# A graph softmax scanned forward in column blocks beside its gathers, with one exchange joined at node level, and a rebuilt second norm

## The edit

The second graph's columns are gathered straight into `big_g`, without slots and copies, with one semaphore for each of six blocks of 47, 47, 47, 47, 75 and 18 columns. VectorE scans a block when it has landed: the destination's term, a running maximum, and the sums, which are scaled by exp(old maximum - new maximum) as the maximum moves, so there is only a forward pass. ScalarE takes the exponentials of blocks 0 to 3 at the end of feed-forward blocks 1 to 4, the others after the feed-forward. An extra gather (before column 40) brings the first destination's row of each partition, found by a count of the nodes that end before it. One exchange over the partitions gives each partition's carried maximum and sums; matrix products put them on the node that they belong to, and they are joined with the node's own after the gather by node. The sums are stored block by block, all behind the gathers. In the second norm, statistics come in parts of 8 and 17 tiles, ScalarE applies them, VectorE copies the transposed rows from PSUM to where the feed-forward reads them, and the attention vectors are folded into the projection's weights. Four of the slots for the experts' rows of the final sum are given up (18 to 14).

```diff
+    GAT_BLOCKS = (47, 47, 47, 47, 75)
+    GAT_W = max(GAT_BLOCKS)
+    ENDS = [sum(GAT_BLOCKS[:k + 1]) for k in range(len(GAT_BLOCKS))] + [C2]
+    COLS = 1 + HEADS + CH + HEADS
...
-            gather_all(C2G, SLOTS, gat_slot, src_sorted, gat_dram, S["gat_free"], gat_in)
-            pool.wait_ge(S["sums_ready"], 1)
-            pool.dma_start(sums_dram.rearrange("(p c) r -> p (c r)", p=P), GT[:, 0:C2, :].rearrange("p c r -> p (c r)")).then_inc(S["sums_sent"], 16)
-            pool.wait_ge(S["sums_sent"], 16)
+            for k in range(C2):
+                if k == FIRST_AT:
+                    pool.wait_ge(S["first_ready"], 1)
+                    pool.indirect_dma_start(first_row[:, :], None, gat_dram,
+                                            bass.IndirectOffsetOnAxis(ap=first_i[:, 0:1], axis=0)).then_inc(first_in, 16)
+                pool.indirect_dma_start(GT[:, k, :], None, gat_dram,
+                                        bass.IndirectOffsetOnAxis(ap=src_sorted[:, k:k + 1], axis=0)).then_inc(gat_in[sum(k >= end for end in ENDS)], 16)
+            sums_rows = sums_dram.rearrange("(p c) r -> p c r", p=P)
+            for k, end in enumerate(ENDS):
+                begin = ENDS[k - 1] if k else 0
+                pool.wait_ge(S["sums_ready"], k + 1)
+                pool.dma_start(sums_rows[:, begin:end, :].rearrange("p c r -> p (c r)"),
+                               GT[:, begin:end, :].rearrange("p c r -> p (c r)")).then_inc(S["sums_sent"], 16)
+            pool.wait_ge(S["sums_sent"], 16 * len(ENDS))
...
+        def ln_b_act(act):
+            def apply(t):
+                if t >= T5:
+                    act.wait_ge(S["xn_T_b"], t - T5 + 1)
+                nc.scalar.activation(xn[:, t % T5, :], xs[:, t, :], ACT.Identity, scale=rstd[:, 3, t:t + 1],
+                                     bias=mv[:, t, 0:1]).then_inc(S["xn_ready_b"], 1)
+            def take(t):
+                act.wait_ge(S["proj_mm_b"], t + 1)
+                nc.scalar.activation(GT[:, t, :], projected_b(t), ACT.Copy).then_inc(S["proj_taken_b"], 1)
+            taken = 0
+            for n, tiles in enumerate(LN_PARTS):
+                act.wait_ge(S["var_b"], n + 1)
+                nc.scalar.activation(rstd[:, 1, tiles[0]:tiles[-1] + 1], rstd[:, 0, tiles[0]:tiles[-1] + 1], ACT.Sqrt).then_inc(S["std_b"], 1)
+                act.wait_ge(S["scale_b"], n + 1)
+                for t in tiles:
+                    apply(t)
+                    while n and taken <= t - TAKE_LAG:
+                        take(taken)
+                        taken += 1
+            for t in range(taken, NT):
+                take(t)
...
+            def exponentials(nth, view):
+                act.wait_ge(S["exp_in"], nth)
+                nc.scalar.activation(view, view, ACT.Exp).then_inc(S["exp_out"], 1)
...
+                exponentials(i, ex_e[:, :, 0:GAT_BLOCKS[0]])
+            block_act(NBLK - 1, False)
             all_before = NBLK * EX * TB
             for e in range(EX + 1):
                 if e < EX:
                     hidden(P, e, (NBLK * EX + e) * KH, all_before - TB if e == 0 else all_before + e - 1)
                 if e:
                     rows(1, e - 1, all_before + e - 1, (NBLK * (EX // 2) + (e - 1) // 2) * 16)
+            for k in range(NBLK - 2, len(ENDS)):
+                exponentials(k + 1, ex_e[:, :, 0:ENDS[k] - ENDS[k - 1]])
+            exponentials(len(ENDS) + 1, x_exp)
+            for n, tiles in enumerate((range(0, 20), range(20, NT))):
+                act.wait_ge(S["carry_mm"], n + 1)
+                nc.scalar.activation(node_carry[:, tiles[0]:tiles[-1] + 1, :],
+                                     bank[n][:, 0:len(tiles) * COLS].rearrange("p (t c) -> p t c", c=COLS), ACT.Copy).then_inc(S["carry_copied"], 1)
+            exponentials(len(ENDS) + 2, node_exp[:, :, 0:2 * HEADS])
...
+        def ln_b_pe(pe):
+            def transpose(t):
+                pe.wait_ge(S["xn_ready_b"], t + 1)
+                if t >= 4:
+                    pe.wait_ge(S["xT_done"], t - 3)
+                    last = nc.tensor.transpose(turned_b(t)[:, k * P:(k + 1) * P], xn[:, t % T5, k * P:(k + 1) * P], ident[:, :])
+                last.then_inc(S["xn_T_b"], 1)
+            def project(t):
+                pe.wait_ge(S["xT_done"], t + 1)
+                if t >= 4:
+                    pe.wait_ge(S["proj_taken_b"], t - 3)
+                    last = nc.tensor.matmul(projected_b(t), xT[:, k, t * P:(t + 1) * P], wgat_sb[:, k, :], start=(k == 0), stop=(k == KD - 1))
+                last.then_inc(S["proj_mm_b"], 1)
+            for t in range(NT + 2):
+                if t < NT:
+                    transpose(t)
+                if t > 1:
+                    project(t - 2)
+            pe.wait_ge(S["proj_taken_b"], NT)
...
+            pe.wait_ge(S["before_ready"], NT)
+            for t in range(NT):
+                last = nc.tensor.matmul(bank[4][:, 0:1], before[:, t, :], ones16[:, :], start=(t == 0), stop=(t == NT - 1))
+            last.then_inc(S["first_mm"], 1)
+            pe.wait_ge(S["first_copied"], 1)
+            nc.tensor.matmul(bank[5][0:P - 1, 0:1], ident[:, 1:P], first_f[:, 0:1], start=True, stop=True).then_inc(S["first_mm"], 1)
+            pe.wait_ge(S["first_copied"], 2)
...
-            exchanges = ((HEADS, 0), (HEADS, 0), (HEADS, 1), (NS, 0))
-            def exchange(q):
-                k, shift = exchanges[q]
-                pe.wait_ge(S["cols_ready"], q + 1)
-                nc.tensor.transpose(bank[6][0:k, 0:P], edge_cols[:, 0, 0:k], ident[:, :])
-                nc.tensor.transpose(bank[6][0:k, P:2 * P], edge_cols[:, 1, 0:k], ident[:, :]).then_inc(S["cols_T"], 1)
-                pe.wait_ge(S["across_ready"], q + 1)
-                nc.tensor.transpose(bank[7][:, 0:k], across[0:k, 2, shift:shift + P], ident[0:k, 0:k]).then_inc(S["across_T"], 1)
-            def exchange_between(e):
-                if e in (2, 3):
-                    pe.wait_ge(S["down_taken"], TB + ((NBLK - 1) * EX + e - 1) * TB)
-                    for q in (range(3) if e == 2 else (3,)):
-                        exchange(q)
-                    pe.wait_ge(S["carried"], 3 if e == 2 else 4)
-            block_pe(NBLK - 1, exchange_between)
...
+            pe.wait_ge(S["cols_ready"], 1)
+            for n in range(3):
+                last = nc.tensor.transpose(bank[6][0:NS, n * P:(n + 1) * P], edge_cols[:, n, :], ident[:, :])
+            last.then_inc(S["cols_T"], 1)
+            pe.wait_ge(S["across_ready"], 1)
+            nc.tensor.transpose(bank[7][:, 0:NS], x_max[:, 0:P], ident[0:NS, 0:NS])
+            nc.tensor.transpose(bank[7][:, NS:2 * NS], x_sum[:, 0:P], ident[0:NS, 0:NS]).then_inc(S["across_T"], 1)
+            pe.wait_ge(S["carried"], 1)
+            pe.wait_ge(S["to_node_ready"], NT)
+            for n, tiles in enumerate((range(0, 20), range(20, NT))):
+                for t in tiles:
+                    last = nc.tensor.matmul(bank[n][:, (t - tiles[0]) * COLS:(t - tiles[0] + 1) * COLS], to_node[:, t, :], carry[:, :],
+                                            start=True, stop=True)
+                last.then_inc(S["carry_mm"], 1)
...
+            wide = gate[:, :, :].rearrange("p e t -> p (e t)")[:, 0:KD * CH].rearrange("p (k c) -> p k c", k=KD)
+            for a in range(2):
+                steps.done(V.tensor_tensor(wide, wgat_sb[:, :, 0:CH], att_b[:, a, :].unsqueeze(1).to_broadcast([P, KD, CH]), ALU.mult))
+                steps.done(V.tensor_reduce(wgat_sb[:, :, CH + a * HEADS:CH + (a + 1) * HEADS],
+                                           wide.rearrange("p k (h e) -> p k h e", e=EX), AX, ALU.add))
...
-            statistics("b")
-            apply_turn(0, "b", False)
-            with dve.Fori(1, NT // T5) as i:
-                apply_turn(i, "b", True)
-            for u in range(T5):
...
-                    V.tensor_copy(GT[:, ds(i * SLOTS + u, 1), :].rearrange("p a r -> p (a r)"), gat_slot[:, u, :]).then_inc(S["gat_free"], 1)
-            dve.wait_ge(S["gat_free"], SLOTS + C2G)
...
+            for n, tiles in enumerate(LN_PARTS):
+                part_of = slice(tiles[0], tiles[-1] + 1)
+                for t in tiles:
+                    steps.mark(V.bn_stats(stats[:, t, :], xs[:, t, :]))
+                steps.wait()
+                for t in tiles:
+                    steps.mark(V.bn_aggr(mv[:, t, :], stats[:, t, :]))
+                steps.wait()
+                inverse_deviation(rstd[:, :, part_of], mv[:, part_of, 1], "b", n + 1)
+                V.scalar_tensor_tensor(mv[:, part_of, 0], mv[:, part_of, 0], -1.0, rstd[:, 3, part_of], ALU.mult, ALU.mult).then_inc(S["scale_b"], 1)
+            for t in range(NT):
+                dve.wait_ge(S["xn_T_b"], t + 1)
+                V.tensor_copy(xT[:, :, t * P:(t + 1) * P], turned_b(t).rearrange("p (k n) -> p k n", k=KD)).then_inc(S["xT_done"], 1)
+            for t in range(NT):
```

(166 more changed lines are left out.)

149 lines of the change are left out of this document (38 added, 111 removed).

## What the kernel has to compute

```python
x = x + gnn(layernorm(x), W, bias, src, dst, edge_weight)   # 3125 nodes x 256, 53125 edges
x = x + ffn(layernorm(x)[None], ...)[0]
# in ffn: M = 3125 nodes, HEADS = EXPERTS = 4, 32768 edges and one loop per node
h = (x_flat @ W_gat).reshape(M, HEADS, NUM_EXPERTS)
a_src = (h * att_src).sum(-1)
a_dst = (h * att_dst).sum(-1)
e = leaky_relu(a_src[src] + a_dst[dst], negative_slope=0.2)
e_max = segment_max(e, dst, num_segments=M)
ee = exp(e - e_max[dst])
denom = segment_sum(ee, dst, num_segments=M)
alpha = ee / (denom[dst] + 1e-16)
agg = segment_sum(h[src] * alpha[:, :, None], dst, num_segments=M).reshape(M, 16) + b_gat
scores = layernorm(agg, ln_gamma, ln_beta).reshape(M, HEADS, NUM_EXPERTS).mean(1)
topk_s, topk_i = top_k(scores, 2)
w = softmax(topk_s, axis=-1)
for ei in range(4):
    g = where(topk_i == ei, w, 0.0).sum(-1)
    hh = gelu(x @ W1[ei] + b1[ei])          # 256 -> 512
    out = out + g[..., None] * (hh @ W2[ei] + b2[ei])
```

## The kernel as it stood

| What | Before |
|---|---|
| Median of 3 runs (lowest to highest) | 1442.27 us (1442.24 to 1443.84) |
| The profiled execution's own time | 1441.58 us |
| Its span | 1439.8 us |
| Mean granted TensorE clock | 0.817 |
| Busy: PE, DVE, ACT, POOL | 1037.5, 889.1, 760.7, 740.2 us |

### One profiled run, no edit

One profiled execution on the slowest core, in us unless ns is written; L12 is line 12 of the kernel. 1 busy time (PEld: TensorE's weight loads), 2 busy tenths in 40 slices (PEclk: granted clock), 3 DMA queues, 4 the chain that ended last, 5 costly groups with the idle time before them and its releaser, 6 DMA issues. The chain is left out here.

```text
span 1439.8 us, 21992 instructions
## 1 busy us (share of the span) xinstructions
PE 1037.5 (72%) x4298; PEld 692.0 (48%) x4298; DVE 889.1 (62%) x2754; ACT 760.7 (53%) x1863; POOL 740.2 (51%) x803
## 2 busy tenths in 40 slices
PE   1568898578899887776667759999999980047244
PEld 0345555356667664443333356766766750036122
DVE  7999886777877777877877662111111111586187
ACT  4477999647767767999889523233233230012010
POOL 1140000657777777777777503777777777200600
PEclk9988889667866777989999857999999995578555
DMA  4020000435555543333333530212212210003381
GB/s 127 18 78 1 0 0 0 128 104 189 192 169 192 177 162 103 105 105 102 106 104 104 87 117 13 54 45 48 54 39 54 53 40 10 4 15 129 112 300 62
DMA packets 72676, 126.09 MB, mean 88 GB/s; under 512 B 20612, under 2 KB 51138, under 8 KB 72514
## 3 DMA queue, kind: packets, MB, share of 16 engines
q0 software_dynamic: 31088, 64.94, 17.1%
q1 hardware_dynamic: 38412, 57.59, 11.8%
q10 hardware_dynamic: 3142, 3.20, 0.7%
HBM read 102.18 MB, written 23.49 MB: 87 GB/s over the span
## 5 line engine op out<-in xcount | busy, mean ns | idle before, releaser
L500 POOL DMA_INDIRECT big_m<-h_rows,region x440 | 421.3, 957 | 295.5 <-issue 211.3
L927 PE MATMUL bank<-big_m 128*128 128x256 f32 x880 | 329.2, 497 | 125.5 <-DMA big_m<-h_rows,region 92.0
L500 POOL DMA_INDIRECT gat_slot<-gat_rows,src_sorted x282 | 266.1, 944 | 150.8 <-issue 80.5
L927 PEld LDWEIGHTS bank<-big_m 128*128 128x128 f32 x880 | 185.0, 240 | 244.9 <-DVE xs L1322 110.7
L1322 DVE TENSOR_TENSOR xs<-xs,bank 128x256 f32 x440 | 182.5, 415 | 122.2 <-PE bank L927 97.5
L1444 DVE COPY big_g<-gat_slot 128x24 f32 x282 | 55.8, 198 | 303.9 <-DMA gat_slot<-gat_rows,src_sorted 303.1
L1001 PE MATMUL bank<-big_w,big_h 128*128 128x256 f32 x800 | 185.2, 392 | 4.3 <-ACT big_y L732 3.7
L992 PE MATMUL bank<-big_t,big_w 128*128 (+2 forms) x448 | 177.7, 552 | 0.7 <-ACT big_g L579 0.7
L1001 PEld LDWEIGHTS bank<-big_w,big_h 128*128 128x128 f32 x800 | 157.3, 197 | 34.7 <-issue 12.2
L723 ACT ACTIVATE big_h<-bank,b_sb 128x512 f32<-128x512 f32 (+1 forms) x112 | 71.3, 641 | 100.6 <-PE bank L992 99.6
L992 PEld LDWEIGHTS bank<-big_t,big_w 128*128 128x128 f32 x448 | 81.3, 192 | 86.4 <-issue 85.1
(11 more groups left out here) (310 smaller groups left out, 1483.4 us busy)
## 6 DMA issues: line engine op xcount, KB each, us to landing
big_t<-gat_key_rows SPq DMA_DIRECT2D x24, 768.0 KB, 4.8
expert_rows<-big_y SPq DMA_DIRECT2D x24, 512.0 KB, 3.0
big_m<-h_rows,region POOLq DMA_INDIRECT x440, 2.8
big_w<-expert_rows SPq DMA_DIRECT2D x11, 512.0 KB, 6.2
gat_slot<-gat_rows,src_sorted POOLq DMA_INDIRECT x282, 2.4
big_w<-in_L_ffn_W SPq DMA_DIRECT2D x8, 512.0 KB, 7.6
big_h<-expert_rows SPq DMA_DIRECT2D x8, 512.0 KB, 4.8
gat_sums<-big_g POOLq DMA_DIRECT2D x1, 3372.0 KB, 10.6
```

What stands on the lines that cost most here:

```text
L500: pool.indirect_dma_start(rows[:, k % slots, :], None, table, bass.IndirectOffsetOnAxis(ap=numbers[:, k:k + 1], axis=0)).then_inc(landed[k ...
L927: nc.tensor.matmul(agg_bank(u), S1[:, u, :], msgs[:, u, :], start=True, stop=True).then_inc(S["slots_free"], 1)
```

## Timing with the edit

Change in run time: -4.7%.

The changed kernel takes 1373.61 us (median of 4 runs, 1371.45 to 1375.83), against 1442.26 us before: ratio 0.9525, with a 95% interval of 0.9512 to 0.9538. The profiled execution, the slowest of the four, took 1375.83 us; its span is 1373.8 us, 66.0 us less than before.

A forecast was written before the change was run, and what follows sets the result against it. Bound: the serial path of column gathers, scans, exchanges, store and node gathers. 1442.3 - 80 (overlap) + 5 (join) - 3 (second norm) = 1364 us, range 1350 to 1379.

The forecast's parts named there:

- the serial path of gathers, scans, store and gathers by node: Second graph: column gathers every 1.25 us, then scans, exchanges and store; overlapping them starts node gathers near 1250, minus 80 us.
- TensorE's stall of 95.2 us: TensorE's wait for the exchanges: it goes too, but the output has to wait for the gates anyway.
- Some 11 us from the last gather to the last store: Last gather lands near 1239, 18 columns remain, estimated 7 us, and the last store goes out near 1247.
- 4 us for the store: Last store of sums: small, with earlier parts queued ahead, it takes some 4 us where the whole took 10.9.
- Plus 5 us for the join: After the node gathers: node-level join, one more exponential and some ten instructions, plus 5 us.
- The second norm starts the gathers 6 us earlier: Second norm: starting after 8 tiles, with the attention product folded into the weights, starts the gathers 6 us earlier.
- only 3 us arrive: Of the second norm's 6 us, 3 count, as the last two blocks' exponentials wait for the feed-forward, ending near 1225.
- The gather pace stays at 1.25 us: Column gathers on GpSimd: expected to keep their pace of 1.25 us each.
- the way to a time above 1442 us: Activation engine's exponential waits and a slowed gather stream delay each other by over 78 us: 1450 us; slower, chance 0.03.

## Afterwards

### Why the forecast came near in its sum and missed one term

The main cause of the measured gain is that the softmax scans of the second graph moved beside the gathers of its columns. Before, 83.85 us lay between the start of the last column gather and the store of the sums; after, 13.39 us. With the scans and their exponentials put back behind the gathers, and all else of the change kept, the kernel took 1420.18 us (one run) instead of 1373.61: the overlap is worth 46.6 us, with what the slower gathers cost already taken off. The rest of the gain from 1442.26 us is read from stretches of that kernel's trace and the one before: forward scans with one exchange 12 us (71.6 in place of 83.85), the store in parts 8 us (2.9 in place of 10.9), the second norm 6 us, less 4 us behind the first gather by node, most of it the join.

Point by point:

- *The bound was the serial path of gathers, scans, store and gathers by node; TensorE's stall of 95.2 us was none.* Right. The stall went, the feed-forward's last product ended at 1226.4 (forecast near 1225), and VectorE still waited 12.70 us for the last columns.
- *Some 11 us from the last gather to the last store, then 4 us for the store.* Close: 13.39 and 2.72 us. From the take-up of the 18 columns to the store it was 8.1 us (forecast 1239 to 1247); from the start of the last gather to the take-up 5.3 us, where the forecast had some 3.
- *Plus 5 us for the join.* Close: the stretch behind the first gather by node grew by 3.9 us, the join itself takes 3.4.
- *The second norm starts the gathers 6 us earlier, but only 3 us arrive, because the last exponentials wait for the feed-forward.* The first half was right: the norm takes 5.9 us less (the gathers start 7.2 us earlier, 1.3 us of it because the norm itself began earlier, which the forecast does not speak of). The second did not show in this kernel: the fifth block was done at 1237.46 and the last 18 columns came at 1250.16. But it was covered, not absent. With a wait behind each scan and the loads held back until the sums were stored, the last gather left GpSimd at 1235.06, and VectorE took up the last columns at 1239.69, straight from the fifth block and without a wait for them. With the 1.4 us of landing measured without the loads they were in near 1236.5, an estimate, so about 3 us were lost; 2.4 us of this come from the waits between the scans.
- *The gather pace stays at 1.25 us.* This is the term that was wrong. From the first to the last gather the stream took 366.75 instead of 350.82 us, 15.9 us more, where the forecast had none. The forecast named a slowed stream only as the way to a time above 1442 us, and gave it no price in the sum.

The cause of the slower stream is shown. Beside the 20 scans that VectorE issues in a row at the end of each of the first five blocks, one gather took 1.9 to 5.0 us in place of 0.94; these five are 11.7 of the 15.8 us. Most of the rest lay beside single two-input instructions. With the first block held back until the last gather had landed, the gathers' mean was 944 ns. With the scans left out, it was 955 ns. With the same scans each waiting for the one before, so that VectorE worked longer (7.39 in place of 4.97 us for 20 scans), it was 959 ns, and no gather that started beside them took more than 1.05 us. With the 14 loads of the experts' rows moved away, one gather still took 5.02 us, so the loads are not its cause.

The Trainium skill, in "SBUF — State Buffer", section "Who interferes with whom", has a rule that bears on this: a VectorE instruction with two SBUF inputs contends with a GpSimd instruction that reads SBUF. The scans read two SBUF tensors and an indirect gather reads its column of indices, and by that rule the trace agrees (3.61 us beside the scans, 0.94 us without them). The same page of the Trainium skill, section "Terms", has the pair of ports that the two share held for the full instruction, and the loser blocked for so long. Here a caught gather was held over several instructions: one that started 2.8 us before the end of a run, with one scan every 0.25 us, ended only after the run, others of 1.5 to 1.7 us were let go before its end, and beside scans with gaps none was held like that. Nor is every gather caught: in four of the five runs of scans of the changed kernel, the first gather to start beside them took 0.94 to 1.1 us. What decides it, which access of the gather waits, and whether scans with one SBUF input would do the same, no run here shows.

The second loss was hidden behind the first. The change loads 14 blocks of experts' rows right after the feed-forward (before: 4), and they begin at 1229, where the last columns land. With the scans left out alone, the last gather left 11.1 us earlier, but the kernel gained only 2.6 us: the last store of 216 KB took 7.6 instead of 2.7 us, and the landing 5.5 instead of 4.4. With the loads held back as well, the two took 2.5 and 1.5 us. With the loads alone held back until the sums were stored it gained 2.8 us, with scans left out and loads held back 13.8 us (1359.84 us), and with scans one by one and loads held back, with all of the work kept, 8.1 us (1365.56 us). These differences are uncertain by 1 to 2 us, since the changed kernel was not measured again beside those runs.

The measured median lies 9.6 us above the forecast 1364 us, and its closeness is in part luck. In the profiled execution, which is 11.8 us above, the stream of gathers added 15.9 us and the late landing 2.4 us that the sum did not have, and other terms took 6.6 us back: the first gather came 7.2 us earlier where the sum had 3, and the store and the join were 1.3 and 1.1 us cheaper.

What stays open: the excess of the gathers differs between executions of nearly the same program (11.8 and 15.7 us in two traces). In both, one gather was caught beside each of five runs of scans; the runs don't show what decides for how long.

### What to carry to other kernels

When vector work is moved beside a stream of indirect gathers that GpSimd issues, price the stream anew: count the unbroken runs of two-input VectorE instructions and look in the trace for single gathers several times their usual length, since a mean of 1000 ns against 944 looks harmless and was 15.7 us of the critical path. A wait between such instructions can be cheaper than the run, where VectorE has slack; here it paid only once the loads were out of the way as well (1365.56 against 1370.83 us), and it lengthened the fifth block until VectorE was the bound. And loads that are prefetched as soon as an engine is done are not free if they start when the last small transfers of the critical path are under way; two such losses mask each other, so test them together before calling either of them small.

### What the runs showed of the hardware that was not expected

- An indirect gather of 128 rows takes 0.94 us of GpSimd; beside 20 scans issued in a row most still took 0.94 to 1.11 us, but one in each run was held over several scans, up to 5.02 us. Started beside the same scans with a wait behind each, a gather took at most 1.05 us.
- A 216 KB store from GpSimd's queue went from 2.7 us until the next gather could start to 7.6 us, beside 14 loads of 512 KB on another queue; the last gather's column was taken up 1.4 to 2.3 us after the gather had left GpSimd where none of these loads was under way, and 4.4 to 5.5 us beside them.
